# A DLRM tower on one core: lookup ids spread by TensorE, padded tables, pair products two steps later

### What is the reference?

```python
e = stack([tbl_f[ids[:, f]] for f in range(27)], axis=1)      # 512 x 27 x 128
dots = einsum('bfd,bgd->bfg', e, e)[:, triu_i, triu_j]        # 512 x 351
h = concatenate([e.reshape(512, -1), dots, dense_ctx], 1)     # 512 x 3823
h = maximum(h @ W_top1 + b_top1, 0)                           # 512 x 512
h = maximum(h @ W_top2 + b_top2, 0)                           # 512 x 256
y = h @ W_top3
```

### What does the change do?

Three things. The ids of the looked up group come in as three rows (6 KB) and are spread over the partitions by matmuls with a row of ones into PSUM, where VectorE compares them, instead of by three broadcast loads of 256 KB. The looked up tables are padded from 1000 to 1024 rows (chunks of 128 instead of 125), their first three halves are loaded ahead of the weights, and `GX` comes first in tiles 2 and 3. The pair products stand six steps behind a tile's last group instead of four, what follows them moves with them, and the transposes of `h1` of the first three tiles go to `h2_ps` instead of `dot_ps`.

```diff
-V = 1000
-VP = 125
-VC = V // VP
+VC = 8
+V = VC * P
...
-SEQ += tuple((t, g) for t in (2, 3) for g in (0, 1, 2, 3, 4, 5, 6, GX, 7))
+SEQ += tuple((t, g) for t in (2, 3) for g in (GX, 0, 1, 2, 3, 4, 5, 6, 7))
...
-BETWEEN = 2
+BETWEEN = 3
...
-SPLITS = (("t", 0), ("t", 1), ("w", 0), ("w", 1), ("w", 2), ("t", 2))
+SPLITS = (("t", 0), ("t", 1), ("t", 2), ("w", 0), ("w", 1), ("w", 2))
...
-        look_ps = (dot_ps[0], dot_ps[1], h2_ps)
+        look_ps = (dot_ps[0], dot_ps[1], dot_ps[0])
+        id_ps = (h2_ps, h1_ps[1], h2_ps)
...
+        def h1t_ps(t, h):
+
+            return dot_ps[h][:, 0:H1 // 2] if t == T - 1 else h2_ps[:, h * H1 // 2:(h + 1) * H1 // 2]
...
-                if n in (AT_START - 1, AT_START + 1):
-                    c = 1 + (n > AT_START)
-                    sp.dma_start(looked_up[:, c, :].bitcast(i32), ids_t[GX * GF + c].partition_broadcast(P)).then_inc(ids_spread[c], 16)
...
-            nc.scalar.dma_start(looked_up[:, 0, :].bitcast(i32), ids_t[GX * GF].partition_broadcast(P)).then_inc(ids_spread[0], 16)
+            nc.scalar.dma_start(ids_int, ids_t[GX * GF:F, :]).then_inc(look_ids_loaded, 16)
...
-                if after(n, 5) is not None:
-                    finish_h1(after(n, 5))
                 if after(n, 6) is not None:
-                    split_h1t_hi(after(n, 6))
+                    finish_h1(after(n, 6))
+                if after(n, 7) is not None:
+                    split_h1t_hi(after(n, 7))
...
-                nc.vector.tensor_scalar(out=ones(q), in0=looked_up[0:VP, c, :].bitcast(i32), scalar1=table_row[0:VP, k:k + 1],
+                nc.vector.tensor_scalar(out=ones(q), in0=id_ps[c][:], scalar1=table_row[:, k:k + 1],
                                         scalar2=None, op0=ALU.is_equal).then_inc(ones_built, 1)
...
-                if after(n, 4) is not None:
-                    split_z(after(n, 4), 0)
-                    split_z(after(n, 4), 1)
-                if after(n, 6) is not None:
-                    split_h1t_lo(after(n, 6))
-                if after(n, 8) is not None:
-                    finish(after(n, 8))
+                if after(n, 5) is not None:
+                    split_z(after(n, 5), 0)
+                    split_z(after(n, 5), 1)
+                if after(n, 7) is not None:
+                    split_h1t_lo(after(n, 7))
+                if after(n, 9) is not None:
+                    finish(after(n, 9))
...
+            def spread_ids(c):
+                nc.tensor.matmul(id_ps[c][:], one_row[:, c * P:(c + 1) * P], ids_float, start=True, stop=True).then_inc(ids_spread, 1)
...
+            pe.wait_ge(look_ids_ready, 2)
+            spread_ids(0)
+            spread_ids(1)
+            look_up_half(0)
+            look_up_half(1)
+            pe.wait_ge(ones_built, VC)
+            spread_ids(2)
...
-                if after(n, 4) is not None:
-                    sum_pairs_and_dense(after(n, 4))
-                if after(n, 5) is not None:
-                    transpose_h1(after(n, 5))
+                if after(n, 6) is not None:
+                    sum_pairs_and_dense(after(n, 6))
                 if after(n, 7) is not None:
-                    second_layer(after(n, 7))
+                    transpose_h1(after(n, 7))
+                if after(n, 8) is not None:
+                    second_layer(after(n, 8))
```

More of the change, by code:

```diff
@@ L57 @@
 for n_ in range((NA - 3) // 2):
-    more = (("w", 3 + 2 * n_), ("w", 4 + 2 * n_)) + ((("t", 3 + n_ // 2),) if n_ in (1, 3, 5) else ())
+    more = (("w", 3 + 2 * n_), ("w", 4 + 2 * n_)) + ((("t", 3 + n_ // 2),) if n_ in (0, 2, 4) else ())
     SPLITS += more
@@ L73, in built @@
 def built(n):
-    return min(VC + 2 * (n + 2), CHUNKS)
+    return min(VC + VC // 2 + 2 * (n + 1), CHUNKS)
 def looked(n):
-    return min(VC + 2 * (n + 1), CHUNKS)
+    return VC if n < 0 else min(VC + VC // 2 + 2 * n, CHUNKS)
 def build(nc, ids, ids_t, tables, w1_emb, w1_rest, w2, b2, w3, dense_t, scratch, out):
@@ L120, in build @@
         looked_up = sb("looked_up", [P, GF, B])
+        ids_int = looked_up[0:GF, 0, :].bitcast(i32)
+        one_row = w_hi[0:GF, HOT0 - 1, 0:GF * P]
+        ids_float = w_lo[0:GF, HOT0 - 1, :]
         table_row = sb("table_row", [P, VC])
@@ L126, in build @@
         h2_ps = bank("h2_ps")
-        look_ps = (dot_ps[0], dot_ps[1], h2_ps)
+        look_ps = (dot_ps[0], dot_ps[1], dot_ps[0])
+        id_ps = (h2_ps, h1_ps[1], h2_ps)
         ids_loaded = sem("ids_loaded")
-        ids_spread = [sem(f"ids_spread{c}") for c in range(GF)]
+        look_ids_loaded = sem("look_ids_loaded")
+        look_ids_ready = sem("look_ids_ready")
+        ids_spread = sem("ids_spread")
         rows_numbered = sem("rows_numbered")
@@ L175, in split_home @@
             kind, k = SPLITS[i]
-            return of[0:VP, W0 + k, :] if kind == "t" else of[:, k, :]
+            return of[:, W0 + k, :] if kind == "t" else of[:, k, :]
         def raw_home(i):
-            return w_raw[0:VP if SPLITS[i][0] == "t" else P, i % W_SLOTS, :]
+            return w_raw[:, i % W_SLOTS, :]
         def ones(q):
             b = q % HOT_SLOTS
-            return (w_hi, w_lo)[b // 6][0:VP, HOT0 + b % 6, :]
+            return (w_hi, w_lo)[b // 6][:, HOT0 + b % 6, :]
         def values(n):
@@ L218, in load_w @@
                     half = VC // 2 * D
-                    src = tables[GX * GF + k // 2].rearrange("(p c) d -> p (c d)", p=VP)[:, k % 2 * half:(k % 2 + 1) * half]
+                    src = tables[GX * GF + k // 2].rearrange("(p c) d -> p (c d)", p=P)[:, k % 2 * half:(k % 2 + 1) * half]
                 elif k < F:
@@ L294, in split_w_hi @@
                 act.wait_ge(w_loaded[i % W_SLOTS], 16 * (i // W_SLOTS + 1))
+                if SPLITS[i] == ("w", HOT0 - 1):
+                    act.wait_ge(ids_spread, GF)
                 if SPLITS[i] == ("w", HOT0):
@@ L316, in split_h1t_hi @@
                 for h in range(2):
-                    act.wait_ge(h1t_done, 2 * t + h + 1)
+                    act.wait_ge(h1t_done, 2 * t + h + 1 if t == T - 1 else 2 * (t + 1))
                     nc.scalar.activation(h1t_hi[:, 2 * h:2 * h + 2, :].rearrange("p c b -> p (c b)"),
-                                         dot_ps[h][:, 0:H1 // 2], ACT.Copy).then_inc(h1t_hi_ready, 1)
-            nc.scalar.dma_start(looked_up[:, 0, :].bitcast(i32), ids_t[GX * GF].partition_broadcast(P)).then_inc(ids_spread[0], 16)
+                                         h1t_ps(t, h), ACT.Copy).then_inc(h1t_hi_ready, 1)
+            nc.scalar.dma_start(ids_int, ids_t[GX * GF:F, :]).then_inc(look_ids_loaded, 16)
             for w in w_turn(-1):
@@ L328, in _ @@
                     split_w_hi(w)
-                if looked(n - 1) % VC == 0 and looked(n - 2) < looked(n - 1):
+                if n == 0 or looked(n - 1) % VC == 0 and looked(n - 2) < looked(n - 1):
                     copy_lookup(looked(n - 1) // VC - 1)
-                if after(n, 5) is not None:
-                    finish_h1(after(n, 5))
                 if after(n, 6) is not None:
-                    split_h1t_hi(after(n, 6))
+                    finish_h1(after(n, 6))
+                if after(n, 7) is not None:
+                    split_h1t_hi(after(n, 7))
             act.wait_ge(dots_copied, 2 * T)
@@ L370, in build_ones @@
                 if k == 0:
-                    dve.wait_ge(ids_spread[c], 16)
+                    dve.wait_ge(ids_spread, c + 1)
                 if q >= HOT_SLOTS:
                     dve.wait_ge(ones_used, q - HOT_SLOTS + 1)
-                nc.vector.tensor_scalar(out=ones(q), in0=looked_up[0:VP, c, :].bitcast(i32), scalar1=table_row[0:VP, k:k + 1],
+                nc.vector.tensor_scalar(out=ones(q), in0=id_ps[c][:], scalar1=table_row[:, k:k + 1],
                                         scalar2=None, op0=ALU.is_equal).then_inc(ones_built, 1)
@@ L404, in split_h1t_lo @@
                     lo = h1t_lo[:, 2 * h:2 * h + 2, :].rearrange("p c b -> p (c b)")
-                    dve.wait_ge(h1t_hi_ready, 2 * t + h + 1)
-                    nc.vector.tensor_tensor(lo, dot_ps[h][:, 0:H1 // 2], hi.bitcast(fp32),
+                    dve.wait_ge(h1t_hi_ready, 2 * t + h + 1 if t == T - 1 else 2 * (t + 1))
+                    nc.vector.tensor_tensor(lo, h1t_ps(t, h), hi.bitcast(fp32),
                                             ALU.subtract).then_inc(h1t_ready, 1)
@@ L419, in finish @@
                                                op1=ALU.mult, accum_out=y[:, t:t + 1]).then_inc(y_ready, 1)
-            dve.wait_ge(rows_numbered, 1)
[L422 to L429, removed]
+            dve.wait_ge(ident_ready, 1)
+            nc.vector.tensor_copy(one_row.rearrange("k (c m) -> k c m", c=GF),
+                                  ident[0:GF, 0:GF].unsqueeze(2).to_broadcast([GF, GF, P])).then_inc(look_ids_ready, 1)
+            dve.wait_ge(look_ids_loaded, 16)
+            nc.vector.tensor_copy(ids_float, ids_int).then_inc(look_ids_ready, 1)
+            dve.wait_ge(rows_numbered, 1)
```

(38 more changed lines are left out.)

### What did one profiled run look like?

One profiled execution on the slowest core, in us unless ns is written; L12 is line 12 of the kernel. 1 busy time (PEld: TensorE's weight loads), 2 busy tenths in 40 slices (PEclk: granted clock), 3 DMA queues, 4 the chain that ended last, 5 costly groups with the idle time before them and its releaser, 6 DMA issues.

```text
span 172.7 us, 3816 instructions
## 1 busy us (share of the span) xinstructions
PE 141.9 (82%) x1606; PEld 111.9 (65%) x1606; DVE 71.6 (41%) x146; ACT 61.5 (36%) x132; POOL 97.7 (57%) x103
## 2 busy tenths in 40 slices
PE   0087949988999978939999958999999379999983
PEld 0064727766888756827888826888778158877752
DVE  1384785487667745631212511152222131451222
ACT  2054481557468724603502400461223003720030
POOL 1377777777777777777777777777775000000000
PEclk9999985899999999999999995799999978999999
DMA  3859878386866984551222551221214310002400
GB/s 65 229 173 313 251 199 249 92 224 214 265 211 195 277 242 106 150 118 48 60 49 64 160 110 47 55 51 47 60 49 137 64 27 0 0 4 78 86 0 4
DMA packets 20253, 20.61 MB, mean 119 GB/s; under 512 B 10714, under 2 KB 13598, under 8 KB 20236
## 3 DMA queue, kind: packets, MB, share of 16 engines
q1 hardware_dynamic: 15770, 13.50, 26.2%
q0 software_dynamic: 3072, 6.30, 15.1%
q10 hardware_dynamic: 1394, 0.56, 1.6%
HBM read 18.58 MB, written 1.77 MB: 118 GB/s over the span
## 4 chain that ended last, share of the span: by engine, by line
PE 55%; DMA 24%; DVE 10%; POOL 3%; ACT 3%; issue 3%; SPq 1%; ACTq 0%; DVEq 0%
PE h_ps L476 35%; DMA scratch_dram<-dots 8%; DMA w_raw<-tbl_dram 8%; PE dot_ps L504 7%; DMA z<-scratch_dram 5%; PE tr_ps L459 5%; DVE w_lo L364 4%; PE h_ps L535 4%; POOL rows L270 3%; DMA rows<-tbl_dram,idx 3%; PE h_ps L469 2%; PE dot_ps L469 2%; DVE dots L383 1%; SPq L198 1%; PE dot_ps L525 1%
## 5 line engine op out<-in xcount | busy, mean ns | idle before, releaser
L270 POOL DMA_INDIRECT rows<-tbl_dram,idx x96 | 96.9, 1009 | 34.2 <-issue 27.7
L286 ACT ACTIVATE emb_sm<-tr_ps 128x384 f32<-128x384 f32 x32 | 17.8, 557 | 81.0 <-PE tr_ps L459 81.0
L476 PE MATMUL h_ps<-w_hi,emb_hi 128*128 128x512 f32 x108 | 46.0, 426 | 0.0
L476 PE MATMUL h_ps<-w_hi,emb_lo 128*128 128x512 f32 x108 | 43.4, 402 | 0.0
L476 PE MATMUL h_ps<-w_lo,emb_hi 128*128 128x512 f32 x108 | 43.3, 401 | 0.0
L359 DVE TENSOR_TENSOR emb_lo<-tr_ps,emb_hi 128x384 fp32r<-128x384 f32 x32 | 17.8, 557 | 58.3 <-ACT emb_hi L291 57.9
L364 DVE TENSOR_TENSOR w_lo<-w_raw,w_hi 128x512 fp32r<-128x512 f32 (+1 forms) x39 | 25.4, 689 | 3.8 <-ACT w_hi L297 3.6
L297 ACT ACTIVATE w_hi<-w_raw 128x512 fp32r<-128x512 f32 (+1 forms) x39 | 22.7, 631 | 10.8 <-DMA w_raw<-tbl_dram 10.0
L476 PEld LDWEIGHTS h_ps<-w_hi,emb_lo 128*128 128x128 f32 x108 | 21.0, 194 | 4.9
L476 PEld LDWEIGHTS h_ps<-w_lo,emb_hi 128*128 128x128 f32 x108 | 21.1, 196 | 3.6
L476 PEld LDWEIGHTS h_ps<-w_hi,emb_hi 128*128 128x128 f32 x108 | 21.1, 195 | 3.7
(11 more groups left out here) (54 smaller groups left out, 108.5 us busy)
## 6 DMA issues: line engine op xcount, KB each, us to landing
w_raw<-w_emb_dram SPq DMA_DIRECT2D x27, 256.0 KB, 3.1
rows<-tbl_dram,idx POOLq DMA_INDIRECT x96, 3.0
w_raw<-tbl_dram SPq DMA_DIRECT2D x6, 250.0 KB
w_raw<-w_rest_dram SPq DMA_DIRECT2D x4, 256.0 KB, 2.9
scratch_dram<-dots SPq DMA_DIRECT2D x4, 176.0 KB, 2.1
looked_up<-ids_t_dram SPq DMA_DIRECT2D x2, 256.0 KB, 5.8
w_raw<-w_dram SPq DMA_DIRECT2D x2, 256.0 KB, 3.5
scratch_dram<-dots SPq DMA_DIRECT2D x3, 112.0 KB, 3.0
```

The costliest lines, as they stand in the source:

```text
L270: nc.gpsimd.indirect_dma_start(out=rows[:, i % ROW_SLOTS, c, :], out_offset=None, in_=tables[f][:, :], in_offset=bass.IndirectOffsetOnAxis ...
L286: nc.scalar.activation(dst, values(n).rearrange("p f b -> p b f"), ACT.Copy).then_inc(emb_sm_ready, 1)
L476: return nc.tensor.matmul(h1_ps[t % 2][:], lo if m == 2 else hi, (w_lo if m == 1 else w_hi)[:, w, :], start=start and m == 0, stop=stop an ...
```

### How fast was the old version?

| | |
|---|---|
| time, median of 3 | 173.04 us (171.86 to 175.38) |
| the profiled execution's own time | 174.52 us |
| its span | 172.7 us |
| busy: TensorE / VectorE / ScalarE / GpSimd | 141.9 / 71.6 / 61.5 / 97.7 us |
| mean DMA rate | 119 GB/s |
| mean granted TensorE clock, share of full speed | 0.951 |

### What did the forecast say?

TensorE was taken to bound the kernel from about 18 us on. 173.0 - 9.9 (round trip) - 4.1 (clock) - 1.5 (start) + 1.7 (tail, VectorE) = 159.2 us; predicted 160 us, range 156 to 166.

### Did it help?

| | before | after |
|---|---|---|
| time, median (four runs each) | 173.81 us (171.86 to 175.38) | 157.78 us (157.34 to 158.44) |
| span of the profiled execution | 172.7 us | 156.1 us |
| mean granted TensorE clock | 0.951 | 0.978 |
| busy: TensorE / VectorE / ScalarE / GpSimd | 141.9 / 71.6 / 61.5 / 97.7 us | 140.4 / 77.8 / 61.8 / 95.5 us |

The account below looks back on a forecast made before the run.

Parts of the forecast that it names:

- The wait for the round trip: TensorE's waits before the pair products while dots go through DRAM: nearly all of 9.9 us should go.
- Two groups more, 4.8 us: Two steps' products and transposes placed ahead of the pair products, claimed to cover the longest wait, 4.0 us.
- The low clock behind the waits: Products slowed after two of the waits for z: 4.1 us should come back at the fast pace.
- The start: First gather waits until 6.82 us for ids arriving beside three broadcasts; replacing those broadcasts saves 1 to 2 us.
- the sum: All terms applied to the old time: 173.0 - 9.9 - 4.1 - 1.5 + 1.7 = 159.2 us.
- Comparing out of PSUM: VectorE's compares of the lookup ids read PSUM, which loads VectorE: perhaps 1 us lost.
- The tail: At the kernel's end, one feature less covers the last round trip: about 0.7 us lost.
- a floor near 158 us: Gathers end near 133.8 us, rows take 3 us, 21 us follow: 158 us, less any earlier gather start.
- the 0.8 us that were put on the sum for the floor: TensorE would graze the gathers' floor, so the likeliest time was put at 160 us, above the 159.2 us sum.
- VectorE's share: The loss of perhaps 1 us on VectorE from comparing out of PSUM.
- the term of 14.0 us: Gain from the pair products' later place: 9.9 us of waits for z and 4.1 us of low clock.
- VectorE stalling the splits of the groups behind z: Slower case: VectorE, blocked behind z or comparisons, stalls group splits and low clock stays; about 174 us, chance 0.03.

### Why was the prediction right?

Predicted were 160 us from a kernel of 173.0; it took 157.8. The main cause is the one named: TensorE no longer stands idle while a tile's dots travel to DRAM and back. With the pair products moved alone, the kernel before went from 175 to 163 us; with them alone put back in the changed kernel, it went from 158 to 171 us.

- *The wait for the round trip, 9.9 us, would nearly all go.* It went from 9.9 to 1.1 us. Two groups more, 4.8 us, covered the longest wait of 4.0 us; what is left is in the last tile.
- *The low clock behind the waits, 4.1 us, would come back.* It did: in 5 us stretches behind the waits the granted clock was 0.52 and 0.66 of full speed, and in the changed kernel it is 1.00 from 60 to 132 us. When the kernel before was kept as it was, but TensorE was given useless matmuls during the waits of the second and third tile, the clock stayed at 1.00 there and the stretch from the first tile's pair products to the last tile's dots shrank from 75.9 to 71.1 us, 4.0 us of it by the clock. So the idleness made it fall.
- *The start was worth 1 to 2 us.* This is the term that was most mis-sized. The first gather started at 3.04 us instead of 6.82, and the first feature's product at 14.86 instead of 18.64, 3.8 us; and the sum had no term for TensorE's waits for gathered rows, 3.6 us before and none after. With the gathers alone held back by 5 us, the changed kernel took 163 instead of 158 us, and TensorE waited 4.6 us for rows. The later pair products alone left the kernel at 163 us, 5 us above the whole change (the changed kernel ran on other chips, so both differences are 3 to 5 us). Sending the gathers' ids ahead of the broadcasts was no substitute: the first gather came at 3.13 us, the first lookup at 11.47 instead of 9.15 us, and nothing was gained. In these runs the gain came only with an early first gather and an early first lookup together; how it divides between the two is open.
- *Comparing out of PSUM would cost about 1 us on VectorE.* It came out the other way. VectorE did spend more, 0.74 us on a piece instead of 0.49. But with the ids copied to SBUF and compared there, the gathers that ran beside the first compares took 1.2 to 1.9 us to issue instead of 0.95, the last one started 3.9 us later, TensorE waited 7.2 us for rows, and the kernel took 160.9 instead of 157.9 us, the cost of the three copies included.
- *The tail would lose 0.7 us.* Behind the last tile's dots 0.8 us were lost. The last tile's wait for z was 1.1 us, and 0.2 us with one feature more to cover it.
- *The gathers' end made a floor near 158 us, and TensorE would graze it.* It did not: the last gather started at 125.7 us instead of 131.7 (in the kernel before it ended at 132.7 us, a little ahead of the 133.8 read from the slices), and TensorE waited for no rows at all. Of these 6.0 us 3.8 are the earlier start and 2.2 the shorter mean issue, 986 ns instead of 1009. So the 0.8 us that were put on the sum for the floor were not needed.
- Not foreseen: with few products left to cover it, the third tile's second layer waits 1.3 us. With that layer behind the first half of the last tile's dots the wait went, but no shorter time was shown.

That the sum, 159.2 us, ended within 1.4 us of the measured time is in part luck. Between the two profiled executions 4.5 us were gained up to the first tile's dots, where the sum had 0.5 (the start less VectorE's share), and 12.9 us from there to the last tile's dots, where it had 14.0: 4.0 us too little in one place, 1.1 too much in the other. A part of the rest is hidden, since the sum started from a median of 173.0 us where the profiled execution of the kernel before took 174.5. The mechanism does not hang on this: the term of 14.0 us, on which the forecast stood, was right to about 1 us.

The way in which it could have been slower, VectorE stalling the splits of the groups behind z, did not occur: VectorE waited 8.4 us for z to arrive, but no wait of TensorE for the groups' splits is in the profile after 40 us. The looked up group's new place in the order made no difference that could be measured (a ratio to the kernel before of 0.910 with the old order, 0.915 with the new one, on two chips).

### What carries over to other kernels?

Place the consumer of a DRAM round trip as many steps behind its producer as the longest measured trip needs, and count in the low clock that follows an idle TensorE: here 4 us on top of 10. When the largest wait goes, look at once for the queue that runs next closest to it, and count what starts it early: here a delay of the gathers by 5 us was expected to be absorbed, and 3 to 5 us of it came through. A VectorE operation that gets slower can still pay if it leaves GpSimd's issuing alone.

### What did the runs show of the hardware?

A compare of VectorE that reads SBUF (128x512, 0.49 us) slows a gather that GpSimd issues beside it, in the first 10 us from 0.95 to between 1.2 and 1.9 us; the same compare out of PSUM (0.74 us) leaves it at 0.95 us. The Trainium skill, SBUF — State Buffer, section "Who interferes with whom", says that an operation of this kind (a tensor_scalar) can enter a mode that takes the pair of ports that VectorE shares with GpSimd, and that the other engine then blocks. The durations agree; the ports themselves no run here shows.

A small load can be held up by a broadcast beside it: the 54 KB of the gathers' ids, issued at 0.74 us, released the first gather at 6.77 us (6.82 in the kernel before) with a broadcast load of 256 KB issued beside them, and at 3.13 us in the same kernel when that broadcast was issued only after they had landed.

Waits of TensorE were followed by the low clock, but not each of them: in the kernel before, the clock from 75 to 80 us was granted at 1.00 although TensorE had waited 2.75 us for z up to 76.75 us; behind its later wait of 4.05 us, up to 139.34 us, it was 0.66.

The granted clock does not matter everywhere: from 20 to 30 us it was 0.66 in the changed kernel and 1.00 with useless matmuls ahead, and TensorE reached its eleventh gathered group at 50.0 and 50.1 us, since VectorE and the rows set the pace there.
